# Turning z by transposing transfers instead of on TensorE, with logits and slot sums moved behind other products

**Profile.** The page is one execution under the profiler, slowest core; times in us unless marked ns, Lnnn a source line. Parts: engine busy times, 40 slices in busy tenths (PEclk is TensorE's granted clock), DMA queues, the critical chain, the costliest instruction groups (busy, mean ns, idle before and its releaser), DMA issues.

```text
span 2154.4 us, 32047 instructions; the slowest of 8 cores (2145.4 to 2154.4 us)
## 1 busy us (share of the span) xinstructions
PE 1989.0 (92%) x11171; PEld 969.2 (45%) x11171; DVE 1044.1 (48%) x1678; ACT 698.1 (32%) x1093; POOL 435.5 (20%) x484
## 2 busy tenths in 40 slices
PE   0799999999999999999999999999999999998564
PEld 0344444444444444444444444444444444444321
DVE  0106445372827365463718273554728172645356
ACT  0321414233241505142331415152432315051356
POOL 0010303022221213031221212030212212031431
PEclk9999999999999999999999999999999999999687
DMA  9844777757575767667575627373553626286377
GB/s 168 221 143 117 216 137 198 148 136 193 110 211 103 213 122 215 137 172 161 126 202 103 218 57 216 97 201 118 144 174 82 216 57 205 82 236 212 108 241 264
DMA packets 65850, 349.12 MB, mean 162 GB/s; under 512 B 8448, under 2 KB 8592, under 8 KB 38304
## 3 DMA queue, kind: packets, MB, share of 16 engines
q1 hardware_dynamic: 56800, 258.70, 37.7%
q0 software_dynamic: 8896, 88.38, 23.3%
HBM read 313.79 MB, written 65.01 MB: 176 GB/s over the span
## 4 chain that ended last, share of the span: by engine, by line
PE 89%; another core or an unknown queue 3%; DVE 2%; issue 2%; ACT 2%; DMA 1%; POOL 0%; DVEq 0%; ACTq 0%; POOLq 0%; SPq 0%
PE ps L606 30%; PE ps L628 10%; PE ps L649 10%; PE ps L676 10%; PE ps L691 9%; PE ps L665 3%; PE ps L719 3%; PE ps L693 3%; PE ps L734 3%; PE ps L709 1%; PE ps L759 1%; PE ps L657 1%; DMA OUT<-Sbf 1%; PE ps L834 1%
## 5 line engine op out<-in xcount | busy, mean ns | idle before, releaser
L606 PE MATMUL ps<-x_fm,wring 128*128 128x512 bf16 x3072 | 674.3, 380 | 6.5 <-DVE o_t L1110 6.5
L606 PEld LDWEIGHTS ps<-x_fm,wring 128*128 128x128 bf16 x3072 | 300.6, 98 | 368.3 <-issue 11.9
L876 ACT ACTIVATE hA<-ps,colsS 128x512 bf16<-128x512 f32 x256 | 176.1, 688 | 814.2 <-PE ps L606 814.2
L1055 DVE TENSOR_TENSOR v_tm<-ps,b2vS 128x512 bf16<-128x512 f32 x128 | 88.5, 692 | 369.9 <-PE ps L649 369.9
L628 PE MATMUL ps<-hA,wring 128*128 128x512 bf16 x1024 | 228.1, 381 | 8.0 <-ACT e_t L905 8.0
L691 PE MATMUL ps<-Sbf,hA 128*128 128x512 bf16 x960 | 226.8, 379 | 0.0
L649 PE MATMUL ps<-wring,hB 128*128 128x512 bf16 x1024 | 223.6, 379 | 0.0
L676 PE MATMUL ps<-v_tm,hB 128*128 128x512 bf16 x960 | 209.6, 379 | 0.0
L368 POOL TENSOR_SCALAR rst<-mv 128x1 f32<-128x1 f32 x64 | 78.2, 1222 | 636.8 <-DVE mv L1097 635.6
L1080 DVE TENSOR_TENSOR S<-ps,S 128x512 f32<-128x512 f32 x224 | 155.0, 692 | 42.4 <-PE ps L676 42.3
L628 PEld LDWEIGHTS ps<-hA,wring 128*128 128x128 bf16 x1024 | 98.3, 98 | 130.2 <-issue 17.8
(11 more groups left out here) (162 smaller groups left out, 1931.5 us busy)
## 6 DMA issues: line engine op xcount, KB each, us to landing
wring<-wd SPq DMA_DIRECT2D x150, 1024.0 KB, 7.3
x_tm<-x SPq DMA_DIRECT2D x64, 512.0 KB, 11.3
Sbf<-S POOLq DMA_DIRECT2D x15, 2048.0 KB, 14.2
x_fm<-xT POOLq DMA_DIRECT2D x16, 1024.0 KB, 10.7
zdram<-z_t SPq DMA_DIRECT2D x64, 256.0 KB, 6.8
OUT<-Sbf SPq DMA_DIRECT2D x32, 512.0 KB, 5.3
wd<-wring SPq DMA_DIRECT2D x10, 1024.0 KB, 10.8
w1eb<-w1e POOLq DMA_DIRECT2D x16, 512.0 KB, 20.4
```

What stands on the lines that cost most here:

```text
L606: mm = t.matmul(p, w[:, kc, (m % 4) * 128:(m % 4 + 1) * 128], src_x[:, kc, :], start=(kc == 0), stop=(kc == NCH - 1))
L876: sc.activation(out=dst[:, m, :], in_=bank(where[(kind, b, m)]), func=AF.Gelu, bias=bias[:, m:m + 1]).then_inc(done, 1)
L1055: v.tensor_tensor(out=v_tm[:, ti, sl], in0=bank(where[("v", b, m)]), in1=b2v[:, sl], op=ALU.add).then_inc(v_v, 1)
```

**Old kernel.**

| what | value |
|---|---|
| time, median of 3 runs | 2155.43 us |
| profiled execution: time, span of its slowest core | 2155.98 us, 2154.4 us |
| granted TensorE clock, mean of the eight cores | 0.975 to 0.977 |
| busy: PE, DVE, ACT, POOL | 1989.0, 1044.1, 698.1, 435.5 us |
| share of PE in the chain that ended last | 89% |
| transposes of z (L709), 512 instructions | 32.9 us busy |
| copies of z on ScalarE (L890), four in the block at 926.67 us | 3.75 us |

**Task.**

```python
# x: (4, 8192, 1024)
q = gelu(x @ W1q + b1q) @ W2q + b2q        # k and v in the same way
scores = einsum('bid,bjd->bij', q, k) / scale * tril(ones)
out = layernorm(einsum('bij,bjd->bid', scores, v)) * ln_w + ln_b
z = layernorm(x + out)
# soft mixture of experts on z: 16 experts with 16 slots each
xn = layernorm(z)
logits = einsum('bnd,des->bnes', unit(xn) * scale, unit(mu))
dispatch = softmax(logits, axis=1)         # over the tokens
combine = softmax(logits over all slots)
slot_in = einsum('bnd,bnes->besd', xn, dispatch)
slot_out = expert_mlp(slot_in)
y = layernorm(z + einsum('besd,bnes->bnd', slot_out, combine))
```

**Patch.** Each tile of z is turned by a transposing DMA transfer, issued on ScalarE's queue after the gelu of h_v, from SBUF to SBUF. The target zT is now the buffer of v, which is free once the v sums (v_acc) of the block have been taken. The logits move from before the ones-product to behind g, the exps with them behind g's evictions, and the slot sums from before h_q to behind it. VectorE takes gamma before the lengths. At the end of the program the last two expert weights, which lie in v's buffer, are loaded after the last logits.

```diff
-    zT = gX[:, :].rearrange("p (t n) -> p t n", n=C)
     v_tm = sb("v_tm", [128, NT, C], BF16)
+    zT = v_tm
...
-        for e in range(8, 16):
+        for e in range(8, 14):
             load_w2e(e)
...
         store_z(last, 3)
+        s.wait_ge(pe_lg, ntile)
+        for e in range(14, 16):
+            load_w2e(e)
         store_e(last)
...
-        def z_transposes(b):
-            for ti in range(NT):
-                t.wait_ge(v_z, NT * b + ti + 1)
-                p = bank16(take(("xt", b, ti), a_xt, NT * b + ti + 1))
-                for dc in range(NCH):
-                    mm = t.transpose(p[:, dc * 128:(dc + 1) * 128], z_t[:, ti, dc * 128:(dc + 1) * 128], ident[:, :])
-                mm.then_inc(pe_xt, 1)
-
         def logit_groups(b):
             if b == 0:
                 t.wait_ge(v_pro, 1)
             for ti in range(NT):
-                t.wait_ge(a_xt, NT * b + ti + 1)
+                t.wait_ge(d_zt[ti], 16 * (b + 1))
...
                 hk_groups(b)
-                hv_groups(b, 0, 6)
-                z_transposes(b - 1)
-                hv_groups(b, 6, 8)
-                logit_groups(b - 1)
+                hv_groups(b)
                 vgamma_groups(b)
...
             g_groups(b)
             if b > 0:
+                logit_groups(b - 1)
+            hq_groups(b)
+            if b > 0:
                 slot_groups(b - 1)
-            hq_groups(b)
             v_groups(b)
...
-        z_transposes(last)
         logit_groups(last)
         slot_groups(last)
...
-        def z_out(b):
+        def turn_z(b):
+
+            if b < last:
+                sc.wait_ge(v_acc, b + 1)
+            else:
+                sc.wait_ge(pe_o, 8 * nblk)
             for ti in range(NT):
-                sc.wait_ge(pe_xt, NT * b + ti + 1)
-                sc.copy(out=zT[:, ti, :], in_=bank16(where[("xt", b, ti)])).then_inc(a_xt, 1)
+                sc.wait_ge(v_z, NT * b + ti + 1)
+                sc.dma_start_transpose(out=zT[:, ti, :].rearrange("p (k n) -> p k n", n=128), in_=z_t[:, ti, :]).then_inc(d_zt[ti], 16)
...
-            gelu("hv", b, 4, 6, hv, b1v, pe_hv, a_hv)
-            if b > 0:
-                z_out(b - 1)
-            gelu("hv", b, 6, 8, hv, b1v, pe_hv, a_hv)
+            gelu("hv", b, 4, 8, hv, b1v, pe_hv, a_hv)
+            if b > 0:
+                turn_z(b - 1)
...
                 vgamma_out(b)
+            g_out(b)
+            if b > 0:
                 load_table(SET_LNEXP)
                 exps(b - 1)
-            g_out(b)
-            if b > 0:
                 load_table(SET_GELU)
...
-            if b > 0:
-                lengths(b - 1)
             gamma_out(b)
             if b > 0:
+                lengths(b - 1)
                 slots_out(b - 1)
```

More of the change, by code:

```diff
@@ L233, in build_nc @@
     d_z = [sem(f"d_z{i}") for i in range(NT)]
+    d_zt = [sem(f"d_zt{i}") for i in range(NT)]
     d_e = sem("d_e")
@@ L264, in build_nc @@
     pe_ga = sem("pe_ga")
-    pe_xt = sem("pe_xt")
     pe_lg = sem("pe_lg")
@@ L283, in build_nc @@
     a_vg = sem("a_vg")
-    a_xt = sem("a_xt")
     a_exp = sem("a_exp")
@@ L596, in take, with hidden @@
             return n % 8
-        def hidden(kind, b, n0, src_x, done, read, lo=0, hi=8):
-            for m in range(lo, hi):
+        def hidden(kind, b, n0, src_x, done, read):
+            for m in range(8):
                 if m % 4 == 0:
@@ L612, in hk_groups, with hv_groups @@
             hidden("hk", b, 10 * b + K0, x_fm, pe_hk, a_hk)
-        def hv_groups(b, lo=0, hi=8):
-            hidden("hv", b, 10 * b + V0, x_fm, pe_hv, a_hv, lo, hi)
+        def hv_groups(b):
+            hidden("hv", b, 10 * b + V0, x_fm, pe_hv, a_hv)
         def hq_groups(b):
@@ L962, in _ @@
             squares(last, ti)
-        z_out(last)
+        turn_z(last)
         load_table(SET_LNEXP)
@@ L1209, in _ @@
         for b in range(nblk):
+            gamma_out(b)
             if b > 0:
                 lengths(b - 1)
-            gamma_out(b)
-            if b > 0:
                 slots_out(b - 1)
```

**Outcome.** The edit cost 8.6% of the run time.

The changed kernel takes 2343.32 us (median of 4 runs, 2336.86 to 2398.15) against 2155.51 us before. The ratio is 1.0862, 95% interval 1.0834 to 1.0890: slower by 8.6%.

A forecast was written before the change was run, and what follows sets the result against it. The prediction took TensorE to bound the kernel: a net 1.6 us per block over 15 blocks gives 24 us, the tail 0, so 2155.4 - 24 = 2131 us, if the transfers are hidden; range 2112 to 2215 us.

The forecast's parts named there:

- What the change takes off TensorE comes off the span; net 1.6 us per block: Whole block: TensorE bounds the chain of waits, so its savings shorten the span, net 1.6 us in each of 15 blocks.
- 24 forecast: All 15 blocks together: the net gain of 1.6 us per block, 24 us.
- the transposes 1.79 us per block: TensorE: removing the 32 transposes of z in each block gains 1.79 us per block.
- the wait for the exps: Products with the folded matrix: they no longer stop behind the exps, so 0.53 us comes back per block.
- new wait where about 10 were booked: Ones-product after h_v: the v sums are ready later than h_v's groups end, about 0.7 us lost per block, semaphore included.
- The copies of z on ScalarE leave too, but ScalarE isn't on the chain: ScalarE in each block: its copies of z vanish, but no time is booked because the chain runs through TensorE.
- A plain 256 KB store lands 6.8 us after issue, so overlapped transfers fit in 15 us: Between v sums and logits: transfers start near 955.3, logits come near 970.2, so 6.8 us landings stay hidden when overlapped.
- The strongest other way: Logits: transfers go one by one, TensorE idles 8.7 us per block, 130 us in all, 2261 us; slower side's chance 0.30.
- The tail: 0: Last block: its transposes stand in the tail, where a transfer is hardly quicker than matmul and copy, gain 0.

**Why the prediction was wrong.**

The main cause: issuing the four transposing transfers of a block, one for each tile of z, holds ScalarE's queue for 18.5 to 23.1 us (20.6 in the mean), and ScalarE's copy of the ones-product (a small product on the sums of v) stands behind them on that queue. TensorE's next products, those of h_k with the folded matrix, which make g, can't go on until this copy has freed a PSUM bank: they wait 171.0 us for it in the 15 blocks. It takes two things together, a thousand small packets per transfer and 5 MB of loads queued just ahead. With 4 of these 5 MB started behind the transfers the kernel took 2135.3 us; with plain copies in rows of 2 KB beside the same loads 2134.2 us; with plain copies in rows of 256 bytes the wait was back, 119.2 to 145.8 us on two cores, and the kernel took 2317.0 us. The Trainium skill, on the page "DMA: Bandwidth & Descriptors", section "Issuing engines are not separate DMA queues", says that DMAs of all issuing engines interleave on the same 16 DMA engines, and that the time to initiate one is usually small relative to the DMA itself. The first half fits these runs, where loads on SyncE's queue take four issues on ScalarE's from 8.3 to 19.65 us; the second doesn't hold here, where one issue took 12.89 of the 17.4 us to its landing.

What the difference of the two profiled spans, 2335.3 - 2154.4 = 180.9 us, is made of, by TensorE's waits and times in both traces (core 2 before, core 7 after; the tail is what follows the last block):

| term | us |
|---|---|
| wait of g's products for ScalarE's copy | +171.0 |
| g's products at a lower granted clock, 258.6 for 228.1 us | +30.5 |
| h_v ends before the v sums are ready, 7.3 + 0.9 | +8.2 |
| tail: wait for turned z, 29.3 for 18.1 + 2.0 | +9.2 |
| transposes of z on TensorE, 16 x 1.79 | -28.6 |
| wait of g's products for the exps | -8.0 |
| sum | +182.3 |

The sum is 1.4 us over the difference of the spans, which stays open.

Point by point:

- "What the change takes off TensorE comes off the span; net 1.6 us per block": right where the transfers don't hold ScalarE up. With the loads started behind the transfers a block takes 117.55 us for 119.38, 1.83 less, or 27 us in 15 blocks against 24 forecast. With z not turned at all the kernel takes 2121.6 us with all cores alike, so the order of logits, exps and slot sums costs nothing. The parts were right too: the transposes 1.79 us per block, the wait for the exps 8.0 us in all, and against them 8.2 us of new wait where about 10 were booked.
- "The copies of z on ScalarE leave too, but ScalarE isn't on the chain": this step failed. It booked ScalarE's side as pure gain and gave the issue of the transfers no time. ScalarE was off the chain with 3.75 us of copies among the h_v groups; with some 20 us in one piece, ahead of the evictions of the next products, it is on it. The slack was there to be read: the sixth group of g needs the bank of the ones-product about 9.8 us after the first issue. At 8.3 us of issue (the loads started behind) nothing waits, at 19.65 us TensorE stands for 10.4 us in that block.
- "A plain 256 KB store lands 6.8 us after issue, so overlapped transfers fit in 15 us": the row was taken for the wrong thing. It is a median time to landing of stores on SyncE's queue, and says nothing of how long an issue of a thousand packets holds its engine, nor of the 5 MB that SyncE's timeline showed queued at that moment. The Trainium skill's page "Advanced Engine Details and Errata", section "X-Bar Transpose (TRN2)", has transposing DMAs as fast as regular ones. By that the transfers would have fitted. These runs don't bear it out: with the loads started behind, the packets of the transposing transfers took 5.3% of the 16 engines' time, those of plain copies of the same 16.8 MB in rows of 2 KB 2.1%, in kernels of equal length, and four transposing issues take 8.3 us where four plain ones take 3.1 us.
- The strongest other way, transfers landing one by one so that TensorE idles 8.7 us per block at the logits, 2261 us: the side was right, the mechanism not. The last of four did land 21.5 us after the first issue (1040.82 + 3.1 - 1022.43), but the logits never waited in a block, since TensorE had been stopped earlier, at a bank that ScalarE hadn't read. That 8.7 us lie near the 11.4 us per block that were measured is luck. With the transfers issued from SyncE, behind the same loads, only the landing was left: 3.7 us per block on the slowest core, 2.0 us in 13 blocks of another, and a time of 2215.0 us.
- Not in the sum: the granted clock. After each wait it was 0.50 for a while, and the products of g took 417 ns in the mean for 381: 30.5 us. It went back with the wait (381 ns with the loads started behind).
- "The tail: 0": mis-sized. All four of the last tiles' transfers are issued after the last square, and TensorE starts on turned z 9.0 us after the last z is written (2183.93 to 2192.96), where matmul and copy needed 3.3 us (2005.78 to 2009.08). The wait there grew by 9.2 us.

Left open: what makes an issue stand still, in particular how the DMA engines share their time between the queues, and at how many outstanding packets it begins. The runs show only that it needs both the small packets and the loads.

**What to carry to other kernels.**

An issue of a DMA is an instruction in its engine's queue, and one with a thousand small packets behind megabytes of queued loads can hold that queue for many microseconds. Before moving work to a DMA, count its packets, look at what the other queues have asked for at that moment, and look at what stands behind the issue on the same engine and how much slack it has. Here starting the loads behind the transfers was enough (2135 us, 20 us less than before the change). Issuing on a queue with nothing urgent behind took back most of the loss but not all (2215 us): the landing was then waited for.

**What the runs showed of the hardware.**

- One issue of a 256 KB transposing DMA held ScalarE for 1.23 to 17.06 us, by what else was queued; the four of a block 18.5 to 23.1 us beside 5 MB of loads, and 6.5 to 8.9 us with 4 of these 5 MB started later. The landing column of the DMA issues showed nothing of it: median 6.7 us.
- Rows of 256 bytes made a plain copy behave in the same way (16.1 us for four in the block shown); rows of 2 KB did not (3.1 us), although they landed later (median 11.0 us).
- TensorE's granted clock had fallen to 0.50, the lower of its two levels (1.2 of 2.4 GHz), in the stretch from 1037.3 us, when the engine had been idle since 1032.6 us. It was still 0.50 over the first 3.04 us of products after the wait, so that a stall of 10.4 us cost about 2 us more once it was over.
